# Attention: the fold of the keys' sums of squares is put right behind the first transposes of a step and writes into another PSUM bank

### What is the reference?

```python
def rms_norm(x, w, eps=1e-6):
    var = jnp.mean(x * x, axis=-1, keepdims=True)
    return w * (x * jax.lax.rsqrt(var + eps))

q = (hidden_states @ Wq).reshape(B, S, 16, 128)
k = (encoder_hidden_states @ Wk).reshape(B, S_enc, 4, 128)
v = (encoder_hidden_states @ Wv).reshape(B, S_enc, 4, 128)
q, k = rms_norm(q, q_norm_w), rms_norm(k, k_norm_w)
k, v = jnp.repeat(k, 4, axis=2), jnp.repeat(v, 4, axis=2)
probs = softmax(jnp.einsum('bqhd,bkhd->bhqk', q, k) / 128 ** 0.5)
out = jnp.einsum('bhqk,bkhd->bqhd', probs, v).reshape(B, S, 2048) @ Wo
```

### What does the change do?

VectorE sums the last chunk of squares directly behind the low part of the turned probabilities of slot 6, ahead of the output product, and copies the folded sums directly behind the first scaling of scores in slot 0. TensorE folds directly behind the first transposes of slot 0, ahead of the first score piece, the projection of values and the product with the values. The fold writes into the spare columns of the keys' bank and no longer of the second scores' bank; so the fold does not wait for a copy of scores, and it is the first projection of keys of the step (slot 1), not the fourth score piece, that waits for the sums to be copied out.

```diff
-        sums_ps = s_ps[1][:, PIECE:PIECE + BLOCKS]
+        sums_ps = kT_ps[:, PIECE:PIECE + BLOCKS]
...
                         dve.tensor_tensor(pT[:rows, bank, 0:n, 1], pT_ps[bank][:rows, 0:n], pT[:rows, bank, 0:n, 0],
                                           ALU.subtract).then_inc(pT_lo_ready, 1)
+                    if project and j == NS - 1:
+                        sum_squares(b, h, 2, SUM_AT[j])
                     if values and j == NS - 1:
                         output(b, h)
                     if scores and j in SCORES:
                         scale_scores(b, h, *SCORES[j][0])
+                    if norm and j == 0:
+                        mean_squares(b, h)
                     if project and j in KEY_AT:
                         keys_hi(b, h, KEY_AT[j])
...
                         scale_scores(b, h, *SCORES[j][1])
-                    if norm and j == 0:
-                        mean_squares(b, h)
...
-                    if project and j in SUM_AT:
+                    if project and j in SUM_AT and j < NS - 1:
                         sum_squares(b, h, 2, SUM_AT[j])
...
-            def project_keys(b, h, g):
+            def project_keys(b, h, g, norm):
...
                 wait_from(pe, k_squared, at(b, h, 2, NC, g))
+                if norm and g == 0:
+
+                    pe.wait_ge(k_ms_ready, at(b, h, 1, Q32, Q32))
...
                 pe.wait_ge(k_summed, at(b, h, 1, NC, NC))
-
-                wait_from(pe, s_copied, at(b, h, 0, NSC, 0))
                 pe.matmul(sums_ps, fold[:].rearrange("p r e -> p (r e)"), k_part[:], start=True, stop=True
                           ).then_inc(sums_ready, 1)
...
                 wait_from(pe, s_copied, at(b, h, 0, NSC, n - 1))
-                if norm and n == 3:
-                    pe.wait_ge(k_ms_ready, at(b, h, 1, Q32, Q32))
...
                     if scores if j == NS - 1 else values:
                         turn_probs(b, h, j)
+                    if norm and j == 0:
+                        fold_sums(b, h)
                     if scores and j in SCORES:
-                        score_piece(b, h, *SCORES[j][0], norm)
+                        score_piece(b, h, *SCORES[j][0])
                     if project and j in KEY_AT:
-                        project_keys(b, h, KEY_AT[j])
+                        project_keys(b, h, KEY_AT[j], norm)
...
-                    if norm and j == 0:
-                        fold_sums(b, h)
                     if scores and j in SCORES:
-                        score_piece(b, h, *SCORES[j][1], norm)
+                        score_piece(b, h, *SCORES[j][1])
```

More of the change, by code:

```diff
@@ L955, in fold_sums, with score_piece @@
                 pe.wait_ge(k_summed, at(b, h, 1, NC, NC))
-                wait_from(pe, s_copied, at(b, h, 0, NSC, 0))
                 pe.matmul(sums_ps, fold[:].rearrange("p r e -> p (r e)"), k_part[:], start=True, stop=True
                           ).then_inc(sums_ready, 1)
-            def score_piece(b, h, q, c, norm):
+            def score_piece(b, h, q, c):
                 n = ORDER.index((q, c))
```

### Where does the old version spend its time?

One profiled execution on the slowest core, in us unless ns is written; L12 is line 12 of the kernel. 1 busy time (PEld: TensorE's weight loads), 2 busy tenths in 40 slices (PEclk: granted clock), 3 DMA queues, 4 the chain that ended last, 5 costly groups with the idle time before them and its releaser, 6 DMA issues. The chain is left out here.

```text
span 3584.8 us, 81698 instructions
## 1 busy us (share of the span) xinstructions
PE 3246.2 (91%) x22418; PEld 3088.7 (86%) x22418; DVE 2506.5 (70%) x6837; ACT 2080.4 (58%) x4100; POOL 1408.6 (39%) x1078
## 2 busy tenths in 40 slices
PE   7779999999999999999999999999999986775454
PEld 5579999999999999999999999999999976664343
DVE  6557777777777777777777777777777764665311
ACT  4456666666666666666666666666666653221232
POOL 1344444444444444444444444444434422110485
PEclk9989999999999999999999999999999998887697
DMA  3322222222222222222222222222222227230587
GB/s 118 119 97 81 80 75 75 74 74 84 75 76 74 77 92 83 76 79 74 81 79 76 74 75 83 76 76 74 74 80 79 76 74 153 67 72 21 152 214 197
DMA packets 246108, 316.94 MB, mean 88 GB/s; under 512 B 96416, under 2 KB 197664, under 8 KB 245792
## 3 DMA queue, kind: packets, MB, share of 16 engines
q1 hardware_dynamic: 225056, 244.83, 21.7%
q10 hardware_dynamic: 8704, 52.50, 4.1%
q0 software_dynamic: 12288, 18.88, 2.8%
HBM read 263.72 MB, written 52.41 MB: 88 GB/s over the span
## 5 line engine op out<-in xcount | busy, mean ns | idle before, releaser
L657 POOL TENSOR_TENSOR attn_kT_lo<-attn_kT_raw,attn_kT_hi 128x416 fp32r<-128x416 f32 (+1 forms) x512 | 497.5, 972 | 932.4 <-DVE attn_kT_hi L791 932.4
L878 DVE TENSOR_TENSOR attn_pT<-attn_pT 128x512 fp32r<-128x512 f32 (+1 forms) x896 | 575.7, 643 | 125.2 <-ACT attn_pT L760 113.0
L1001 PE MATMUL attn_o_ps<-attn_pT,attn_v_hi 128*128 128x256 f32 (+1 forms) x3328 | 641.4, 284 | 7.8 <-DVE attn_pT L878 2.3
L863 DVE CUSTOM_DVE_ANT_0 attn_probs<-attn_s,attn_row_b 128x416 f32<-128x416 f32 (+1 forms) x1024 | 570.5, 567 | 57.4 <-PE attn_s L970 56.2
L718 ACT ACTIVATE attn_probs<-attn_probs,attn_shift,attn_rqb 128x801 f32<-128x801 f32 (+1 forms) x512 | 537.7, 1050 | 76.0 <-DVE attn_shift L904 76.0
L1001 PEld LDWEIGHTS attn_o_ps<-attn_pT,attn_v_hi 128*128 128x128 f32 (+1 forms) x3328 | 548.3, 188 | 34.2 <-DVE attn_pT L878 24.7
L760 ACT ACTIVATE attn_pT<-attn_pT 128x512 fp32r<-128x512 f32 (+1 forms) x896 | 500.1, 558 | 127.3 <-PE attn_pT L984 123.5
L827 DVE TENSOR_TENSOR attn_v_lo<-attn_v,attn_v_hi 128x512 fp32r<-128x512 f32 (+1 forms) x448 | 292.0, 652 | 376.5 <-ACT attn_v_hi L742 376.5
L984 PE MATMUL attn_pT<-attn_ident,attn_probs 128*128 128x128 f32 (+1 forms) x3328 | 512.9, 273 | 2.0 <-ACT attn_probs L718 0.6
L742 ACT ACTIVATE attn_v_hi<-attn_v 128x512 fp32r<-128x512 f32 (+1 forms) x448 | 253.9, 567 | 391.3 <-PE attn_v L948 329.7
L1001 PE MATMUL attn_o_ps<-attn_pT,attn_v_lo 128*128 128x256 f32 (+1 forms) x1664 | 464.5, 279 | 0.0
(11 more groups left out here) (204 smaller groups left out, 6323.8 us busy)
## 6 DMA issues: line engine op xcount, KB each, us to landing
attn_row_b<-scratch_rows SPq DMA_DIRECT2D x128, 544.0 KB, 3.8
attn_row_b<-scratch_rows SPq DMA_DIRECT2D x128, 416.0 KB, 3.6
attn_c_raw<-ctxT ACTq DMA_DIRECT2D x32, 1602.0 KB, 7.4
scratch_qT<-query_qw SPq DMA_DIRECT2D x16, 1024.0 KB, 4.4
attn_q_raw<-scratch_qT SPq DMA_DIRECT2D x32, 512.0 KB, 3.3
scratch_oT<-attn_oT SPq DMA_DIRECT2D x128, 128.0 KB, 1.8
rec_oT<-scratch_oT SPq DMA_DIRECT2D x32, 512.0 KB, 6.8
scratch_rows<-attn_factors_T SPq DMA_DIRECT2D x520, 1.9 KB, 1.3
```

The lines of the kernel that those rows point to most:

```text
L657: pool.tensor_tensor(kT_lo[:, h % 2, a:z], kT_raw[:, g % 2, 0:z - a], kT_hi[:, h % 2, a:z], ALU.subtract).then_inc(kT_lo_ready, 1)
L863: dve.tensor_tensor_reduce(out=probs[:, h % 2, q, a:z], in0=s_bank(n)[:, 0:z - a], in1=krb[:, a:z], scale=1.0, scalar=LOWEST, op0=ALU.mult ...
L878: dve.tensor_tensor(pT[:rows, bank, 0:n, 1], pT_ps[bank][:rows, 0:n], pT[:rows, bank, 0:n, 0], ALU.subtract).then_inc(pT_lo_ready, 1)
L1001: last = pe.matmul(o_ps[:], v[:n, hh // 2, t, head], pT[:n, bank, i, low], start=t == 0 and n3 == 0, stop=t == NT - 1 and n3 == 2)
```

### How fast was the old version?

| | |
|---|---|
| time before, median of 3 runs | 3586.97 us (3585.51 to 3588.78) |
| profiled execution | 3586.53 us, span 3584.8 us |
| TensorE matmuls (PE) busy | 3246.2 us, 91% of the span |
| TensorE weight loads (PEld) busy | 3088.7 us, 86% |
| VectorE (DVE) busy | 2506.5 us, 70% |
| ScalarE (ACT) busy | 2080.4 us, 58% |
| GpSimd (POOL) busy | 1408.6 us, 39% |

### What was predicted before the run?

The prediction took TensorE to bound the steps, so new waits at the fold are paid in full: 32 boundaries of 1.25 us and 32 of 1.0 us give 72 us, for 3658 us, between 3638 and 3676.

### Did it help?

The changed kernel takes 3659.43 us (median, 3657.69 to 3662.30) against 3588.42 us before (both are medians of five runs; the three runs of the kernel before that stand above had 3586.97 us): 71 us longer, a ratio of 1.02 with a 95% interval of 1.0186 to 1.0214. The profiled execution's span grew from 3584.8 to 3659.0 us.

A forecast was written before the change was run, and what follows sets the result against it.

The forecast's parts named there:

- TensorE had nothing to give back: TensorE in the attention is busy for 499.01 of 500 us, so the change could take away next to no wait.
- The size of the waits: TensorE at the fold waits 1.2 us from head 1 to 2, 0.95 from 3 to 0, none from even to odd.
- the waits would not shrink from step to step: Waits at the fold follow from TensorE's own transposes of slot 6 through ScalarE and VectorE, so they stay the same.
- The sum, 72 us over 64 boundaries: Waits at the fold with handover: 32 boundaries of 1.25 us and 32 of 1.0 us add 72 us.
- nothing disappears: The fold, the last sum and the copies are only moved, so no work is saved.
- the way to the other side: Matmul spans hide waits at the fold's old place and fourth score piece; removing them gives 3575 us; faster by over 0.2%: 0.04.

### Why was the prediction right?

The cause of the longer time is a new wait on an engine that had none to spare. In the changed kernel TensorE comes to the fold right behind the first transposes of a step, and at every boundary from an odd head to an even one it then stands still for 0.95 or 1.21 us until VectorE has finished the last sum of squares: its weight loads waited for that sum 66 times, 72.3 us in all (0.9 us before), and the kernel takes 71 us more (3588.42 to 3659.43 us). With the fold alone put back to its old place, and all else as changed, the kernel took 3590.51 us.

| kernel | weight loads' wait for the last sum, us in all | matmuls' wait for it, us in all | time over before, us |
|---|---|---|---|
| the change | 72.3 | 56.5 | 71.0 |
| the change with the fold one score piece later | 42.2 | 18.8 | 30.3 |
| the change with the last sum ahead of the low part | 24.6 | 10.1 | 25.2 |
| the change with the fold at its old place | 0.2 | 0 | 2.2 |

In the first three the time grew by 11 to 15 us more than the matmuls waited, about 0.2 us for each of the 64 boundaries. A fold that has waited is recorded as starting together with its weight load (both at 522.06 us in one case), so that the time of this load, else hidden behind a matmul, counts as busy matmul time; that this is the difference is a reading that no run separated.

Point by point:

- That TensorE had nothing to give back: right. It was busy for 499.01 of 500 us before, and the wait that the change takes away, for a copy of scores, cost nothing: with the old fold place but without that wait the kernel is no faster (3590.51 us).
- The size of the waits, read from the trace before as the end of the sum at its new place less TensorE's arrival (1.2 us from head 1 to 2, 0.95 us from 3 to 0, none from an even head to an odd one, 0.05 us each for the handover): right. The trace after has 1.21, 0.95 and 0 us of idle time, and the load starts 0.05 us behind the sum's end.
- That the waits would not shrink from step to step: right. They are set by a chain that begins with TensorE's own transposes of slot 6, the last of a step, and goes through ScalarE's copy (0.60 us), VectorE's low part (the sum starts 0.61 us behind its start) and the sum (0.60 us); between its transposes and the fold TensorE has only a short product and four transposes to do where no projection of values lies in slot 6. Over the whole run all 32 waits from head 1 to 2 lie between 1.21 and 1.22 us.
- The sum, 72 us over 64 boundaries, each at the full length of its wait and the handover: right for the boundaries, and partly luck for the total. From one fold to the next, the steps that end in a waiting fold grew by 1.00 us (from 3 to 0) and 1.25 us (from 1 to 2) in the median, 72 us for 32 of each, and the other two kinds of step by 0.03 and 0.06 us, 3 us in all. The main steps together grew by 76.5 us; the first of them hold one wait of 2.24 us. In the two profiled executions what lies ahead of the main steps was 5.1 us shorter with the change (205.0 against 210.1 us), and what lies behind them 2.8 us longer, for which no run shows a cause. So the predicted 3658 us, 1.4 us below the measured median, came closer than the terms that it leaves out.
- That nothing disappears, as operations are only moved: true of the operations, not of the busy time. VectorE's fell from 2506.5 to 2433.8 us with the same 6837 instructions, for a reason told below. It was worth nothing, as VectorE doesn't bound the steps: with the fold at its old place VectorE was busy for 1495.75 us of 2000 against 1554.61 us before, and that kernel was no faster than the one before.
- That slack hidden in modelled matmul spans might take the waits up, the way to the other side: it did not, as the steps grew by the whole waits. A hidden part was seen only with the fold one score piece later, where the loads waited 42.2 us in all and the kernel took 30.3 us more.

The reordering on VectorE was needed by the move and was not enough for it. With the fold moved alone and the sum left behind the output product, TensorE waited at every boundary, 1.37 to 1.80 us in four successive steps and 211 us in all, and the kernel took 3851 us in its one execution. Still open is whether the 2.2 us that the kernel with the fold at its old place takes above the one before (1.0001 to 1.002 times) belong to the other PSUM bank, to the first key projection's wait for the copied sums or to VectorE's order.

### What carries over to other kernels?

When an instruction is moved forward on a saturated in-order engine, subtract its arrival from the end of its latest input in the trace before, boundary by boundary: in this kernel each positive difference was paid in full, and the removed wait, which had not shown in the trace before, gave nothing back. Look at every parity of the pipeline, since the one step in two that lacks a filler (here the projection of values in slot 6) may be the one that waits. Moving the producer forward can repair such a place in part: with the last sum moved one instruction further ahead, 46 of the 71 us were gone.

### What did the runs show of the hardware that was not expected?

Waits on TensorE can cost more than their length. With the fold moved alone, and so with waits of 1.37 to 1.80 us at every boundary, the granted clock fell at times to 0.50 of full speed, 1.2 of 2.4 GHz, about 1 us behind the end of a wait and for some 3 us (1103.5 to 1106.5 us in one case); its mean over 2000 us was 0.98, and the kernel took 52 us more than its waits add up to. With the change, and so with waits of 0.95 and 1.21 us at every second boundary, it stayed at 1.00 from 500 to 2500 us; only the one wait of 2.24 us in its first steps, which ended at 217.66 us, was followed by 0.50 (from 219 to 222 us). Section "What's actually happening" of the page "TensorE: Matmul & The Clock Gate" of the Trainium skill says that the gate is set by how busy the array has been recently and has these two levels; the rows with 0.50 and 1.00 agree.

VectorE's busy time depends on what GpSimd does beside it. In the kernel before, the sum of the two halves of the denominators (L834, 2 elements per partition) took 0.156 us in the median, but 0.88 us at one place, where GpSimd ran the subtraction of the keys' low part from 1527.17 to 1528.09. It was so throughout: 63 of the 128 sums started while that subtraction ran, took 0.75 to 0.88 us and ended 0.015 to 0.018 us behind it. From the timeline of the kernel before:

```profile
1527.17 0.92 POOL L657 TENSOR_TENSOR attn_kT_lo<-attn_kT_raw,attn_kT_hi 128x416 fp32r<-128x416 f32 x1
...
1527.23 0.88 DVE L834 TENSOR_TENSOR attn_den<-attn_den_parts 128x2 f32<-128x2 f32 x1
```

The cast of the keys (L791) has such cases too: 31 of its 512 took 1.40 to 1.48 us, each beside GpSimd's subtraction for the next context (L645), against 0.361 us in the median; with the change none beside it took over 0.378 us. The same sum and the cast from 500 to 2500 us, first of the kernel before, then of the changed one (busy us, mean ns):

```profile
L791 DVE CAST attn_kT_hi<-attn_kT_raw 128x416 fp32r<-128x416 f32 x376 | 162.7, 433 | 4.9 <-ACT attn_kT_raw L728 4.9
...
L834 DVE TENSOR_TENSOR attn_den<-attn_den_parts 128x2 f32<-128x2 f32 x94 | 46.9, 498 | 0.0
```

```profile
L791 DVE CAST attn_kT_hi<-attn_kT_raw 128x416 fp32r<-128x416 f32 x364 | 132.6, 364 | 15.5 <-ACT attn_kT_raw L728 13.6
...
L834 DVE TENSOR_TENSOR attn_den<-attn_den_parts 128x2 f32<-128x2 f32 x91 | 15.9, 174 | 0.0
```

Over a whole run the two differences, 0.324 us for 128 sums and 0.069 us for 512 casts, come to 77 us, about the 72.7 us by which VectorE's busy time fell. Section "SBUF: two separate sides" of the page "SBUF — State Buffer" of the Trainium skill says that VectorE and GpSimd share a pair of ports as an exclusive lock, so that the later of two operations that need it stands still until the other ends. The row above, in which the short sum ends at 1528.11, 0.02 us behind GpSimd's subtraction, agrees. Not every overlap did this: 63 other sums ran in the last part of another GpSimd operation, the power of the key norms (L664), and took 0.155 to 0.156 us, which a lock held to that operation's recorded end would not allow (the profile's spans of GpSimd are rough). No run here changed the overlap alone.
